# Gate and second-input products of the second layer's experts in the common rotation of PSUM banks

### Which function is being tuned?

```python
sg = xf @ shared_gate_w.T
su = xf @ shared_up_w.T
shared_out = jax.nn.silu(sg) * su @ shared_down_w.T
topk_idx, w, _scores = _route(xf, router_w, correction_bias)
combine = jnp.zeros((S, E), xf.dtype).at[jnp.arange(S)[:, None], topk_idx].add(w)
g = jnp.einsum('sc,ech->esh', xf, gate_w)
u = jnp.einsum('sc,ech->esh', xf, up_w)
h = jax.nn.silu(g) * u
hw = h * combine.T[:, :, None]
routed = jnp.einsum('esh,ehc->sc', hw, down_w)
return (shared_out + routed).reshape(B, T, C)
```

### What does the change do?

The gate and the second input get their banks from `use()`, as all other tiles do, and the rotation has five banks from the fourth run on. The semaphores of the two fixed banks (`g_full`, `g_free`, `u_full`, `u_free`) give way to the common `full` and to the `free` of each bank.

```diff
-NARROW = (0, 1, 2)
+NARROW = (0, 1, 2, 4, 5)
...
-        PV, GATE, UP, Y = 3, 4, 5, 6
+        PV, Y = 3, 6
...
                     if kind == 0:
-                        st.gate(m, j)
+                        st.gate(m, j, use())
                     elif kind == 1:
                         st.gated(m, j)
-                        st.up(m, j, use() if j >= T_SHARED else None)
+                        st.up(m, j, use() if j >= T_SHARED else None, use())
...
 # SyncE, fetch_gu
-                        sp.wait_ge(u_full, tile_no(before[0], T_SHARED + before[1]) + 1)
+                        filled(sp, self.up_use[tile_no(before[0], T_SHARED + before[1])])
...
 # VectorE
                 def gated(self, m, j):
                     tile, r = tile_no(m, j), j % 2
                     dve.wait_ge(tanh_done, tile + 1)
-                    dve.scalar_tensor_tensor(hidden[:, r], hidden[:, r], 1.0, ps[:, GATE], ALU.add, ALU.mult)\
-                       .then_inc(g_free, 1)
+                    dve.scalar_tensor_tensor(hidden[:, r], hidden[:, r], 1.0, ps[:, self.w_g[1]], ALU.add, ALU.mult)\
+                       .then_inc(free[self.w_g[1]], 1)
...
                 def made(self, m, j):
-                    tile, r = tile_no(m, j), j % 2
-                    if self.w_u is None:
-                        dve.wait_ge(g_free, tile + 1)
-                    else:
-                        released(dve, self.w_u)
-                    dve.wait_ge(u_full, tile + 1)
-                    dve.tensor_tensor(hidden[:, r], hidden[:, r], ps[:, UP], ALU.mult).then_inc(u_free, 1)
+                    r = j % 2
+                    released(dve, self.w_g if self.w_s is None else self.w_s)
+                    filled(dve, self.w_u)
+                    dve.tensor_tensor(hidden[:, r], hidden[:, r], ps[:, self.w_u[1]], ALU.mult)\
+                       .then_inc(free[self.w_u[1]], 1)
...
 # ScalarE
-                def gate(self, m, j):
+                def gate(self, m, j, w):
                     tile, r = tile_no(m, j), j % 2
-                    act.wait_ge(g_full, tile + 1)
+                    filled(act, w)
                     after(act, h_lo, tile - 1)
-                    act.activation(hidden[:, r], ps[:, GATE], ACT.Tanh, scale=0.5).then_inc(tanh_done, 1)
+                    act.activation(hidden[:, r], ps[:, w[1]], ACT.Tanh, scale=0.5).then_inc(tanh_done, 1)
...
                 def made(self, m, j):
                     tile, r = tile_no(m, j), j % 2
-                    act.wait_ge(u_free, tile + 1)
+                    released(act, self.w_u)
...
 # TensorE
                 def narrow(self, before):
-                    for bank in (GATE, UP, Y, Y + 1):
+                    for bank in (Y, Y + 1):
                         after(pe, free[bank], before[bank])
...
-                    after(pe, g_free, tile_no(m, j))
-                    matmul3(pe, ps[:, GATE], gu, fxt, slice(0, P), slice(0, S), KD).then_inc(g_full, 1)
+                    matmul3(pe, take(w), gu, fxt, slice(0, P), slice(0, S), KD).then_inc(full, 1)
...
-                    after(pe, u_free, tile_no(m, j))
-                    matmul3(pe, ps[:, UP], gu, fxt, slice(P, 2 * P), slice(0, S), KD).then_inc(u_full, 1)
+                    matmul3(pe, take(w), gu, fxt, slice(P, 2 * P), slice(0, S), KD).then_inc(full, 1)
```

More of the change, by code:

```diff
@@ L1227, in layer1 @@
         c_step = sem("c_step")
-        g_full = sem("g_full")
-        u_full = sem("u_full")
         tanh_done = sem("tanh_done")
-        g_free = sem("g_free")
-        u_free = sem("u_free")
         h_hi = sem("h_hi")
@@ L1453, in combine, with gate, up @@
             def combine(self, m, w): pass
-            def gate(self, m, j): pass
+            def gate(self, m, j, w): pass
             def gated(self, m, j): pass
-            def up(self, m, j, w): pass
+            def up(self, m, j, ws, w): pass
             def made(self, m, j): pass
@@ L1555, in load_tile, with up @@
                     sp.dma_start(stage[j % 2], w_tiles[j]).then_inc(staged[j % 2], 16)
+                up_use = {}
+                def up(self, m, j, ws, w):
+                    self.up_use[tile_no(m, j)] = w
                 def fetch_gu(self, x):
@@ L1908, in combine @@
                        .then_inc(combined, 1)
+                def gate(self, m, j, w):
+                    self.w_g = w
                 def gated(self, m, j):
@@ L1912, in gated, with up @@
                     dve.wait_ge(tanh_done, tile + 1)
-                    dve.scalar_tensor_tensor(hidden[:, r], hidden[:, r], 1.0, ps[:, GATE], ALU.add, ALU.mult)\
-                       .then_inc(g_free, 1)
-                def up(self, m, j, w):
+                    dve.scalar_tensor_tensor(hidden[:, r], hidden[:, r], 1.0, ps[:, self.w_g[1]], ALU.add, ALU.mult)\
+                       .then_inc(free[self.w_g[1]], 1)
+                def up(self, m, j, ws, w):
                     r = j % 2
[L1918 to L1923, removed]
-                def made(self, m, j):
-                    tile, r = tile_no(m, j), j % 2
-                    if self.w_u is None:
-                        dve.wait_ge(g_free, tile + 1)
-                    else:
-                        released(dve, self.w_u)
-                    dve.wait_ge(u_full, tile + 1)
-                    dve.tensor_tensor(hidden[:, r], hidden[:, r], ps[:, UP], ALU.mult).then_inc(u_free, 1)
+                    self.w_s, self.w_u = ws, w
+                    if ws is not None:
+                        filled(dve, ws)
+                        released(dve, self.w_g)
+                        dve.tensor_tensor(hidden[:, r], hidden[:, r], ps[:, ws[1]], ALU.mult)\
+                           .then_inc(free[ws[1]], 1)
+                def made(self, m, j):
+                    r = j % 2
[3 more added lines that the diff above has]
+                       .then_inc(free[self.w_u[1]], 1)
                 def norm_out(self, m, pair, w):
@@ L2046, in combine, with gate, up @@
                     act.activation(combine_t[:], ps[:, w[1]], ACT.Copy).then_inc(free[w[1]], 1)
-                def gate(self, m, j):
+                def gate(self, m, j, w):
                     tile, r = tile_no(m, j), j % 2
-                    act.wait_ge(g_full, tile + 1)
+                    filled(act, w)
                     after(act, h_lo, tile - 1)
-                    act.activation(hidden[:, r], ps[:, GATE], ACT.Tanh, scale=0.5).then_inc(tanh_done, 1)
+                    act.activation(hidden[:, r], ps[:, w[1]], ACT.Tanh, scale=0.5).then_inc(tanh_done, 1)
+                def up(self, m, j, ws, w):
+                    self.w_u = w
                 def made(self, m, j):
                     tile, r = tile_no(m, j), j % 2
-                    act.wait_ge(u_free, tile + 1)
+                    released(act, self.w_u)
                     after(act, down_done, tile - 1)
@@ L2252, in gate_up, with up @@
                     return gu_res[:, j]
-                def up(self, m, j, w):
-                    if w is not None:
-                        bank = take(w)
+                def up(self, m, j, ws, w):
+                    if ws is not None:
+                        bank = take(ws)
                         if j == T_SHARED:
```

### What did one profiled run look like?

One profiled execution on the slowest core, in us unless ns is written; L12 is line 12 of the kernel. 1 busy time (PEld: TensorE's weight loads), 2 busy tenths in 40 slices (PEclk: granted clock), 3 DMA queues, 4 the chain that ended last, 5 costly groups with the idle time before them and its releaser, 6 DMA issues. The chain is left out here.

```text
span 2231.5 us, 28181 instructions
## 1 busy us (share of the span) xinstructions
PE 1973.1 (88%) x9952; PEld 1378.7 (62%) x9952; DVE 1188.9 (53%) x3586; ACT 857.1 (38%) x1571; POOL 583.6 (26%) x654
## 2 busy tenths in 40 slices
PE   5999999999859999999997377898999998989987
PEld 3555555555448777787776345566666666656665
DVE  4556566666244333433332355666666666666664
ACT  1444354544435444444443123233333333333322
POOL 1112221222210000000000244444544444444432
PEclk7577689986779999999998566899999999999998
DMA  5424355432040000000000455141414142413122
GB/s 102 68 51 66 58 77 87 77 59 39 29 152 1 29 29 29 29 1 29 29 20 19 110 142 148 43 128 44 136 44 135 44 132 47 121 42 111 63 90 90
DMA packets 95070, 153.45 MB, mean 69 GB/s; under 512 B 10449, under 2 KB 53201, under 8 KB 94929
## 3 DMA queue, kind: packets, MB, share of 16 engines
q1 hardware_dynamic: 94928, 151.64, 28.9%
HBM read 90.78 MB, written 18.87 MB: 49 GB/s over the span
## 5 line engine op out<-in xcount | busy, mean ns | idle before, releaser
L1055 PE MATMUL f_ps<-f_h_hl,f_w 128*128 128x512 f32 x1152 | 298.2, 396 | 8.3 <-DVE f_h_hl L956 6.5
L956 DVE TENSOR_TENSOR f_h_hl<-f_h_f,f_h_hl 128x512 fp32r<-128x512 f32 x192 | 131.7, 691 | 325.5 <-ACT f_h_hl L996 325.5
L488 DVE CUSTOM_DVE_ANT_0 a_ps<-a_ps,a_causal 128x128 f32<-128x128 f32 (+3 forms) x512 | 235.1, 523 | 96.6 <-PE a_ps L637 96.3
L1055 PEld LDWEIGHTS f_ps<-f_h_hl,f_w 128*128 128x128 f32 x1152 | 215.7, 188 | 63.4 <-DVE f_h_hl L956 9.8
L558 ACT ACTIVATE a_probs<-a_ps 128x384 f32<-128x384 f32 (+1 forms) x384 | 188.1, 526 | 156.4 <-PE a_ps L650 148.7
L1720 DVE CUSTOM_DVE_ANT_0 l_ps<-l_ps,l_band 128x192 f32<-128x192 f32 (+1 forms) x512 | 163.4, 364 | 148.4 <-PE l_ps L2152 144.2
L994 ACT ACTIVATE f_h_f<-f_ps,f_b 128x512 f32<-128x512 f32 x192 | 132.2, 688 | 266.3 <-PE f_ps L63 265.1
L63 PE MATMUL l_ps<-l_fxt,l_gu_ring 128*128 128x512 f32 x768 | 216.6, 420 | 0.0
L1666 POOL TENSOR_TENSOR l_h_hl<-l_hidden,l_h_hl 128x512 fp32r<-128x512 f32 x96 | 131.8, 1374 | 284.7 <-ACT l_h_hl L2058 284.7
L434 POOL TENSOR_SCALAR_AFFINE_SELECT a_probs<-a_probs 128x512 f32<-128x512 f32 (+1 forms) x96 | 78.6, 819 | 468.1 <-ACT a_probs L558 468.1
L63 PE MATMUL f_ps<-f_xm,f_w 128*128 128x512 f32 x768 | 200.5, 396 | 0.0
(11 more groups left out here) (211 smaller groups left out, 3413.5 us busy)
## 6 DMA issues: line engine op xcount, KB each, us to landing
l_gu_ring<-gu_scratch SPq DMA_DIRECT2D x64, 512.0 KB, 3.3
l_down_ring<-down_scratch SPq DMA_DIRECT2D x64, 256.0 KB, 3.2
a_q_st<-a_qk SPq DMA_DIRECT2D x96, 128.0 KB, 4.4
a_k_st<-a_qk SPq DMA_DIRECT2D x96, 128.0 KB, 6.7
l_q_st<-l_rot_hl SPq DMA_DIRECT2D x96, 128.0 KB, 4.6
l_x<-x SPq DMA_DIRECT2D x16, 512.0 KB, 4.1
f_stage<-in_f_w_dram SPq DMA_DIRECT2D x6, 1024.0 KB, 5.3
a_x<-in_x_dram SPq DMA_DIRECT2D x8, 512.0 KB, 3.8
```

Source lines behind the costliest of these rows:

```text
L488: ins = dve.tensor_tensor_reduce(out=tile, in0=tile, in1=causal[:, S - wide:S], scale=1.0, scalar=-3.0e38, op0=ALU.add, op1=ALU.max, accum ...
L956: dve.tensor_tensor(h_hl[:, r, 1, 0], h_f[:, r], raw(h_hl[:, r, 0, 0]), ALU.subtract)\
L1055: ins = pe.matmul(ps[:, 4 + k], w2_hl[:, a, j, k * P:(k + 1) * P], h_hl[:, r, b, 0], start=(j == 0 and i == 0), stop=(j == TILES0 - 1 and ...
```

### What were the times without the change?

| | before |
|---|---|
| median of 3 runs | 2239.93 us (2237.38 to 2244.02) |
| profiled execution | 2233.2 us, span 2231.5 us |
| mean granted clock | 0.882 |
| PE busy | 1973.1 us (88%), 9952 matmuls |
| PEld busy | 1378.7 us (62%) |
| DVE busy | 1188.9 us (53%) |
| ACT busy | 857.1 us (38%) |
| POOL busy | 583.6 us (26%) |

### What did the forecast say?

TensorE was taken to bound the kernel where the change acts. From 2239.9 us, 19.7 us of bank waits were taken off and 8 us given back, about 2228 us, with a range of 2214 to 2243 us.

### Faster or slower?

The kernel now needs 2.3% more time.

The changed kernel takes 2301.73 us (median of 4 runs, 2275.67 to 2312.82), the kernel before 2241.97 us (median of 4 runs, 2237.38 to 2244.92). The ratio is 1.023, with a 95% interval of 1.014 to 1.032; the run of 2312.82 us is left out of it, as it lies more than 1.5% above the fastest. So the kernel became slower, by 60 us from median to median and by 32 to 71 us by the interval. The interval is wide since single runs differ with the mean granted clock: one had a span of 2273.9 us at 0.883, the profiled one 2301.8 us at 0.871. The change touches all 96 hidden tiles, the shared ones as well as those of experts.

What follows compares the result with a forecast made beforehand.

Steps and rivals of the forecast that it cites:

- TensorE bounds the stage, and only its waits can be won: Attention beside experts: TensorE busy 90.77 of 100 us, VectorE 65.06 us, clock 0.97; products stay, so only waits can go.
- The fixed banks of gate and second input were idle reserve: Feed-forward's two fixed banks: no wait for them stood among TensorE's waits, so they were taken as free for the rotation.
- Where another tile falls in between, the second input takes its own gate's bank and may wait some tenths of a microsecond: Hidden tiles: second input's product takes the gate's bank one beat later, waiting for tanh (0.596 us) and VectorE's product (0.680 us).
- the term given back: 8 us added for two things together: longer waits for GpSimd's masked weights and second-input products waiting for the gate's bank.
- the sum: The forecast total: 2239.9 us, less 19.7 us of bank waits, plus 8 us given back, about 2228 us.
- Four waits for a bank of the rotation, 19.7 us, mostly go: TensorE's waits of 6.6, 5.5, 4.3 and 3.3 us over 700 us; most of the 19.7 us was expected to go.
- TensorE's wait for the attention weights that GpSimd masks grows: The largest TensorE wait, 17.7 us, unrelated to banks; a TensorE that arrives earlier was to stand there longer.
- The slower case named in the prediction: Gate and second input coupling in most of 96 hidden tiles, 0.35 us each, costing 34 us: 2254 us.

### Why was the prediction wrong?

The forecast was 2228 us, 12 us below the 2239.9 us it started from; measured were 2301.73 us against 2241.97 us. The main cause: 32 of the 96 second-input products were given the bank of their own gate, and TensorE, which bounds this stage, stood 51.7 us (1.6 us each) until VectorE had read the gate. With these pauses the granted clock of the stage fell from 0.97 to 0.94, which by an estimate from these shares cost about 26 us more. With that bank alone passed over the changed kernel took 2220.84 us; with a wait for the gate's reading added to the kernel before at the same 32 products, and no bank shared, that kernel took 2305.96 us against 2235.19 us without them.

- **TensorE bounds the stage, and only its waits can be won.** The first half is right: TensorE was busy 652 of the 710 us in which attention and feed-forward run side by side, and what made the kernel slower was TensorE's idle time (35.5 us more) and its clock.
- **The fixed banks of gate and second input were idle reserve.** Wrong, and this is where the reasoning began to fail. That no wait for them stood in the trace showed that a gate bank of its own was enough to hide the time from product to reading. It did not show that the bank was free. The fixed banks kept apart two tiles that lie one beat from each other.
- **Where another tile falls in between, the second input takes its own gate's bank and may wait some tenths of a microsecond.** The mechanism was right; its size was the step that failed. The estimate counted tanh (0.596 us) and VectorE's product (0.680 us), named VectorE's scores ahead of them but gave them no time, and never counted the tiles. Measured were 1.6 us each, up to 2.4, in 32 tiles. In VectorE's program the row maxima, and in one beat of the trace a residual sum, statistics and the negated maxima as well, stand before the gate. With VectorE reading the gate ahead of these, the waits shrank to 12.1 us and the time to 2229.47 us. So the term given back was not part of 8 us but 51.7 us and the clock.
- **The clock was missing in the sum.** Each microsecond of wait was priced at one microsecond. The kernel before with the 32 waits added stood 46.3 us in them and became 71 us slower (58 to 87 by the interval); in its profile the stage is 64 us longer, and the granted clock there fell from 0.97 to 0.95. The Trainium skill ("TensorE: Matmul & The Clock Gate", section "A second HAM failure mode: psum-queue depth-cycling") describes the same shape: short idle times between groups of matmuls, from the cycling of PSUM banks, which make the clock swing between its two levels. By that, 32 short pauses cost more than their length, and the traces here agree.
- **Four waits for a bank of the rotation, 19.7 us, mostly go.** They do go: with the own gate's bank passed over, none of the four is left in the stage, and little of a like kind came up (3.0 and 0.8 us). But attention tiles now waited 19.8 us (8.3, 9.0 and 2.5 us) until VectorE had read a gate or a second input, waits that the kernel before does not have. So the exchange of banks as such won nothing.
- **TensorE's wait for the attention weights that GpSimd masks grows.** Wrong in sign: 17.7 us before, 6.1 us after, 10.9 us with the own gate's bank passed over. Why it shrank is not shown.
- **The slower case named in the prediction** was this coupling, spread over all 96 tiles at 0.35 us, and it came to 2254 us: 34 us of waits where 51.7 us were measured, and no clock. The way to a slower kernel was seen, its cost was put too low.

A gain of the size that was forecast does lie in the five banks, but not where it was forecast: with the own gate's bank passed over, the second layer took 992.2 us in place of 1007.3 us, 15.1 us less. Some 8 us of it lie ahead of the first gate, where the fourth run already rotates over five banks in place of three; 4.8 us lie where attention and feed-forward run side by side, the only stretch that the sum looked at, and 2.4 us behind it. No run shows which tiles won the 8 us. Had the total come out as forecast, that would in good part have been luck.

### What carries over to other kernels?

Before tiles go into a common rotation, list for each tile who held its bank last, and how long that holder needs through the queues of the engines that read it: the dangerous case is a tile that comes to the bank of its own predecessor in the same chain. The Trainium skill ("Perfetto Trace Analysis", section "Matmuls") advises that independent matmul groups rotate through different banks, so that the reading of one overlaps the next; in the changed kernel the gate and the second input of one tile lay in one bank in 32 cases, and there the overlap was gone. A missing wait for a fixed buffer is no sign that the buffer is idle; it may be what the buffer is there for, and a wait on the engine that bounds the kernel is to be priced with the clock that may fall behind it.

### What did the runs show of the hardware?

Thirty-two pauses of TensorE of 2.4 us at most, in a stage where it is otherwise busy, were enough to lower the granted clock: 0.97 in the kernel before, 0.94 and 0.95 in the two kernels that have all 32, and 0.98 in the two changed kernels that have none or eleven. In the trace of the changed kernel the clock is at its lower level for the 2 us from 1711 us, behind a pause of 2.37 us that ended at 1708.57 us. In the kernel with 32 waits added, 46.3 us of waiting made the stage 64 us longer. The first layer, whose code is the same in all, also started the second one at another time in each profile (1221.6 to 1237.8 us), so layers are to be compared by their own spans and not by the total alone.
